# Storing weight copies from SBUF instead of a DRAM-to-DRAM copy, and reordering the early weight loads, in an attention and gated-FFN kernel

## The diff under test

Five things. The two DRAM-to-DRAM transfers go; in tile 3 all sixteen query/key blocks are stored in float16 from their SBUF buffers as they land, tiles 2 to 4 read float32 and tiles 5 to 7 the copy. The raw quarters of pairs 9 and 10 (blocks 18 to 21) are stored in tile 0, with pair 11, and tile 1 loads blocks 18 to 23 as float16 quarters from there; so in tile 0 the loads that overwrite those blocks wait for their stores. The down-weight loads of tile 0 come after the gate/up load of the same block, two for each of blocks 0 to 5 and then one for each of blocks 6 to 17. At the start of tile 1 two loads of x (`xt_load(4)` and `xt_load(5)`) move from ahead of the form stores to between the first six of them and the last three. Two loads of tile 7 move a little later. The semaphores' counts follow.

```diff
--- before.py
+++ after.py
@@ -67,13 +67,14 @@
 AFTER.update({9 + 14 * r + at: [8 + 3 * r + n] for r in range(3) for n, at in enumerate((1, 4, 12))})
 AFTER.update({9 + 14 * (3 + r) + at: [17 + 2 * r + n] for r in range(2) for n, at in enumerate((1, 12))})
 
-GU_BEFORE = [0, 4, 8] + [19 + 9 * (t - 3) for t in range(3, NT)]
+GU_BEFORE = [0, 4, 9] + [20 + 9 * (t - 3) for t in range(3, NT)]
 
 FORM_SEQ = [11] + list(range(11))
 FORM_SET = {j: (n + 1) % 2 if j == 11 else (j + 1) % 2 for n, j in enumerate(FORM_SEQ)}
 FORM_NTH = {j: 1 if j == 11 else j // 2 + 1 + (j + 1) % 2 for j in FORM_SEQ}
 HALF_FORMS = {0: {22: (11, 0), 23: (11, 1)}, 2: {2 * j - 1 + half: (j, half) for j in range(11) for half in range(2)}}
-RAW_AFTER = {0: {7: [11]}, 1: {0: [0], 1: [1], 2: [2], 3: [3, 4], 4: [5, 6], 5: [7], 6: [8], 7: [9, 10]}}
+RAW_SEQ = [9, 10, 11] + list(range(9))
+RAW_AFTER = {0: {7: [9, 10, 11]}, 1: {0: [0], 1: [1], 2: [2], 3: [3, 4], 4: [5, 6], 5: [7], 6: [8]}}
 SUMS_AFTER = {0: {7: [11]}, 2: {1: [0], 2: [1], 3: [2, 3], 4: [4, 5], 5: [6], 6: [7], 7: [8, 9, 10]}}
 
 THETA = 10000.0
@@ -229,7 +230,7 @@
     wo16_d = nc.dram_tensor("wo16_d", [128, 8192], F16).ap()
     wgf_d = nc.dram_tensor("wgf_d", [NLOAD, 128, 2048], F16).ap()
     wa21_d = nc.dram_tensor("wa21_d", [NPR, 128, 1024], F16).ap()
-    wqk16_d = nc.dram_tensor("wqk16_d", [8, 128, 1040], F16).ap()[:, :, 0:1024]
+    wqk16_d = nc.dram_tensor("wqk16_d", [16, 128, 1024], F16).ap()
     cst = {k: nc.inline_tensor(v, "c_" + k).ap() for k, v in _host_tables().items()}
 
     with ExitStack() as top:
@@ -285,7 +286,7 @@
                  "rope_c", "rope_s", "rope", "mask", "rec", "nrm", "r1", "bn1", "ag1", "y", "h",
                  "r2", "bn2", "ag2", "fin", "carry", "m_mm", "m_ad", "used", "hform", "hsum", "wform", "wsum7",
                  "w2_mm", "x1_mm", "x6_mm", "z7_mm", "x5_mm", "z4_mm", "x3_mm", "p1", "p7", "u2", "a_last", "a_rest",
-                 "c11", "c22", "c21", "ty", "sform", "fst0", "fst1", "raw_st0", "raw_st1", "wo0", "wo1", "wo2", "wo3", "wo_st", "wqk_st", "warm",
+                 "c11", "c22", "c21", "ty", "sform", "fst0", "fst1", "raw_st0", "raw_st1", "wo0", "wo1", "wo2", "wo3", "wo_st", "wqk_st0", "wqk_st1", "wqk_st2", "warm",
                  "form_st", "out_st2", "y1", "tail6", "tail3", "aside0", "aside1", "aside2"]
         names += [f"{n}{i}" for n in ("gu_ld", "qk_ld") for i in range(3)]
         names += [f"{n}{i}" for n in ("rot", "xt_ld", "out_st") for i in range(2)]
@@ -416,9 +417,9 @@
                 return (g0_home[hc], g0_ld[hc], 16) if hc < 12 else (gu[hc % 3].ap(), gu_ld[hc % 3], 16 * (hc // 3 - 3))
             h = hc % HOMES
             if t == 1:
-                return home[h], gu_ld[h] if h < 3 else wo_ld[h - 3], 16 * ((GU_BEFORE[1] if h < 3 else 0) + hc // HOMES + 1)
+                return home[h], gu_ld[h] if h < 3 else wo_ld[h - 3], 16 * ((GU_BEFORE[1] if h < 3 else 0) + hc // HOMES + 1 + (hc >= 18))
             if t == 2:
-                return home[h], gu_ld[h] if h < 3 else wo_ld[h - 3], 16 * ((GU_BEFORE[2] + 3 if h < 3 else 3) + 2 * (hc // HOMES + 1))
+                return home[h], gu_ld[h] if h < 3 else wo_ld[h - 3], 16 * ((GU_BEFORE[2] + 3 if h < 3 else 3 + (h > 3)) + 2 * (hc // HOMES + 1))
             if hc % 9 >= 3:
                 return gx_home[hc % 9 - 3], G[f"gx{hc % 9 - 3}"], 16 * (hc // 9 + 1)
             return gu[hc % 9].ap(), gu_ld[hc % 9], 16 * (GU_BEFORE[t] + 3 + hc // 9 + 1)
@@ -432,20 +433,25 @@
             h, k = n % HOMES, t - STRASSEN[0]
             if h < 3:
                 return home[h], gu_ld[h], 16 * (GU_BEFORE[t] + 3 + n // HOMES + 1)
-            return home[h], wo_ld[h - 3], 16 * (9 + 6 * k + n // HOMES + 1)
+            return home[h], wo_ld[h - 3], 16 * (9 + (h > 3) + 6 * k + n // HOMES + 1)
 
         def load_used(t, n):
 
             j, m = ENTRIES[2 * n + 1]
             return PART_MM[m], pair_no(t, j) + 1
 
+        def qk_stored(i):
+
+            return G[f"wqk_st{i % 3}"], 16 * (i // 3 + 1)
+
         def sums_done(j):
 
             return G["sform"], 4 * FORM_SEQ.index(j) + 4
 
         def raw_stored(j):
 
-            return raw_st[FORM_SET[j]], 64 * FORM_NTH[j]
+            n = RAW_SEQ.index(j)
+            return raw_st[n % 2], 64 * (n // 2 + 1)
 
         def gate_up_done(t):
 
@@ -1849,11 +1855,13 @@
 
             def qk_load(t, i):
                 n = 16 * (t - 2) + i
-                if n == 8:
-                    e.wait_ge(G["wqk_st"], 32)
+                if t == 4 and i >= 3:
+                    e.wait_ge(*qk_stored(i - 3))
+                if t == 5 and i < 3:
+                    e.wait_ge(*qk_stored(13 + i))
                 if n >= 3:
                     e.wait_ge(G["qk_mm"], 32 + n - 2)
-                e.dma_start(out=qk[n % 3], in_=wqk_d[i] if i < 8 else wqk16_d[i - 8]).then_inc(qk_ld[n % 3], 16)
+                e.dma_start(out=qk[n % 3], in_=wqk_d[i] if t <= 4 else wqk16_d[i]).then_inc(qk_ld[n % 3], 16)
 
             def gu_load(t, hc):
 
@@ -1864,6 +1872,8 @@
                     e.wait_ge(G["u_mm"], HC * plain(t) + hc - 8)
                 elif t == 1 and hc < 3:
                     e.wait_ge(G["u_mm"], HC - 2 + hc)
+                    if hc == 0:
+                        e.wait_ge(*raw_stored(10))
                     if hc:
                         e.wait_ge(*sums_done(11))
                         e.wait_ge(*raw_stored(11))
@@ -1880,13 +1890,15 @@
                 elif hc >= 15:
 
                     e.wait_ge(G["u_mm"], hc - 2)
+                    if hc >= 21:
+                        e.wait_ge(*raw_stored((hc - 3) // 2))
                 elif hc == 14:
                     e.wait_ge(G["r1"], 8)
                 else:
 
                     e.wait_ge(G["qk_mm"], 32)
                 dst, loaded, _ = block_of(t, hc)
-                if t == 2:
+                if t == 2 or t == 1 and hc >= 18:
                     j = hc // 2
                     if hc % 2 == 0:
                         e.wait_ge(*raw_stored(j))
@@ -1922,8 +1934,8 @@
                 for s in range(3 * nth, 3 * nth + 3):
                     if s < 3 and t <= STRASSEN[0]:
                         e.wait_ge(G["u_mm"], HC * (t - 1) + 22 + s)
-                        if s == 0:
-                            e.wait_ge(*(raw_stored(10) if t == 2 else sums_done(10)))
+                        if t == 3 and s == 0:
+                            e.wait_ge(*sums_done(10))
                     elif s < 3:
                         e.wait_ge(*load_used(t - 1, NLOAD - HOMES + s))
                     else:
@@ -1947,6 +1959,8 @@
                     e.dma_start(out=four(wform_d[g]), in_=wd3[:, 4 * g:4 * g + 4, 0:512]).then_inc(G["form_st"], 16)
                     e.dma_start(out=four(wform_d[3 + g]),
                                 in_=wd3[:, KC + 4 * g:KC + 4 * g + 4, 512:1024]).then_inc(G["form_st"], 16)
+                xt_load(4)
+                xt_load(5)
                 for g in range(3):
                     e.wait_ge(G["wsum7"], g + 1)
                     e.dma_start(out=wform_d[6 + g], in_=aside[g]).then_inc(G["form_st"], 16)
@@ -1996,24 +2010,21 @@
             g0_loads(10, 12)
             for hc in range(HC):
 
-                if hc < 12:
-                    wd_load(2 * hc)
-                    wd_load(2 * hc + 1)
                 if 3 <= hc < 6:
                     gu_load(0, 9 + hc)
                 elif 12 <= hc < HC - 3:
                     gu_load(0, hc + 3)
-                if hc == HC - 4:
-                    for a in (0, 4):
-                        e.dma_start(out=wqk16_d[a:a + 4], in_=wqk_d[8 + a:12 + a]).then_inc(G["wqk_st"], 16)
+                if hc < 6:
+                    wd_load(2 * hc)
+                    wd_load(2 * hc + 1)
+                elif hc < 18:
+                    wd_load(6 + hc)
             for t in range(1, NT):
                 nxt = t + 1 < NT
                 k = t - 2
                 if t == 1:
                     gu_load(t, 0)
                     e.wait_ge(G["s_mm"], 16 * t + 1)
-                    xt_load(4 * t)
-                    xt_load(4 * t + 1)
                     form_stores()
                     e.wait_ge(G["form_st"], 16 * 9)
                     x16_load(t + 1, 0)
@@ -2032,14 +2043,10 @@
                     xt_load(4 * t + 1)
                     ring_forms(t, 1)
                     if t == 2:
-                        e.wait_ge(*raw_stored(9))
-                        e.wait_ge(*raw_stored(10))
+                        e.wait_ge(*raw_stored(8))
                     elif t == 3:
                         e.wait_ge(*sums_done(10))
                     wo_load()
-                    if not nxt:
-                        gx_load(5)
-                        gx_load(6)
                     if nxt:
                         e.wait_ge(G["m_mm"], use_of(k, 1, 0))
                         e.wait_ge(G["hform"], 8 * k + 5)
@@ -2047,6 +2054,9 @@
                             qk_load(t + 1, i)
```

(24 more changed lines are left out.)

## What the kernel has to compute

```python
qkv = x @ W_qkv                      # 16 heads of 64, rotary on q and k
# windows of 128, each looks at itself and one window back, causal
attn = softmax(where(mask, -max, bq @ bk.T))
x = layernorm(x + (attn @ bv) @ W_out)
gate = x @ (w_gate / 127).T          # HIDDEN = 3072, int32 weights
up   = x @ (w_up / 127).T
h = silu(gate) * up
x = layernorm(x + h @ (w_down / 127).T)
```

## The kernel as it stood

| what | value |
|---|---|
| time, median of 3 runs | 1549.58 us (1549.08 to 1636.59) |
| the profiled execution | 1555.91 us, span 1554.4 us on its slowest core |
| spans of all cores | 1538.5 to 1554.4 us |
| TensorE matmul busy | 1476.9 us (95%) |
| mean granted TensorE clock, slowest core | 0.986 |
| DMA queue of GpSimd / of SyncE, share of 16 engines | 72.2% / 11.5% |
| moved by DMA | 331.29 MB |

### One profiled run, no edit

How to read it: one execution, slowest core, us unless ns; L and a number is a source line. 1 busy time by engine, 2 the same in 40 slices (tenths; PEclk the granted TensorE clock), 3 DMA queues, 4 the chain that set the end, 5 groups by cost and what they waited for, 6 DMA issues and landing times.

```text
span 1554.4 us, 29178 instructions; the slowest of 8 cores (1538.5 to 1554.4 us)
## 1 busy us (share of the span) xinstructions
PE 1476.9 (95%) x10135; PEld 840.7 (54%) x10196; DVE 848.1 (55%) x1476; ACT 581.9 (37%) x869; POOL 333.9 (21%) x617
## 2 busy tenths in 40 slices
PE   6899999697999999999999999999999999999997
PEld 2444445343445444446774577656775577745443
DVE  0763137343358565675547745586456755576325
ACT  1642234231133322434444444535445344434210
POOL 7002113011021331212313122212322122221100
PEclk9999999898999999999999999999999999999999
DMA  9999988999968897879869788697887798596951
GB/s 145 198 195 174 145 118 241 192 208 220 244 203 222 205 273 247 229 205 264 284 199 274 186 266 278 186 268 195 279 273 203 174 288 270 186 273 135 180 145 55
DMA packets 121374, 331.29 MB, mean 213 GB/s; under 512 B 16400, under 2 KB 24720, under 8 KB 119568
## 3 DMA queue, kind: packets, MB, share of 16 engines
q0 software_dynamic: 88784, 268.47, 72.2%
q1 hardware_dynamic: 32448, 60.95, 11.5%
HBM read 347.71 MB, written 50.86 MB: 256 GB/s over the span
## 4 chain that ended last, share of the span: by engine, by line
PE 79%; DMA 13%; issue 3%; DVE 2%; SPq 1%; ACT 1%; POOL 1%; DVEq 0%; ACTq 0%; POOLq 0%
PE sc L815 19%; PE sc L865 15%; PE dn L687 13%; PE dn L555 8%; PE dn L772 6%; PE pvb L865 4%; PE dn L562 3%; DMA turn<-turn 3%; DMA y_fm<-wform_d 3%; PE pvb L555 2%; PE sc L555 2%; DMA qk_all<-wqk_d 2%; PE sc L603 1%; PE pvb L562 1%; PE pvb L624 1%
## 5 line engine op out<-in xcount | busy, mean ns | idle before, releaser
L1058 ACT ACTIVATE work<-sc,consts 128x1024 f16<-128x1024 f32 x112 | 129.4, 1200 | 187.9 <-PE sc L603 187.8
L1500 DVE TENSOR_TENSOR h_sb<-work,sc 128x512 bf16<-128x512 bf16 x94 | 64.6, 687 | 214.8 <-PE sc L815 197.7
L815 PE MATMUL sc<-y_fm,gu 128*128 128x512 f16 (+2 forms) x736 | 160.1, 375 | 6.5 <-DVE h_sb L1500 4.4
L687 PE MATMUL dn<-wd,h_sb 128*128 128x512 bf16 x541 | 127.3, 383 | 6.9 <-issue 2.4
L1107 ACT ACTIVATE work<-sc,consts 128x512 bf16<-128x512 f32 x94 | 64.5, 687 | 180.2 <-PE sc L815 180.1
L555 PE MATMUL dn<-x,qk_all 128*128 128x512 f16 x512 | 120.9, 379 | 0.0
L815 PEld LDWEIGHTS sc<-y_fm,gu 128*128 128x128 f16 x736 | 71.4, 99 | 91.3 <-issue 12.4
L772 PE MATMUL dn<-wo,work 128*128 128x512 f16 x496 | 113.2, 379 | 4.6 <-issue 2.3
L1856 POOL DMA_DIRECT2D qk_all<-wqk_d x96 | 53.3, 557 | 246.7 <-PE sc L555 102.5
L687 PEld LDWEIGHTS dn<-wd,h_sb 128*128 128x128 bf16 x576 | 54.3, 98 | 65.7 <-issue 5.6
L1283 DVE TENSOR_TENSOR work<-work,mask 128x1024 f16<-128x1024 f16 x112 | 75.5, 688 | 24.5 <-ACT work L1058 24.4
(11 more groups left out here) (300 smaller groups left out, 2621.3 us busy)
## 6 DMA issues: line engine op xcount, KB each, us to landing
wo<-wgf_d POOLq DMA_DIRECT2D x96, 512.0 KB, 5.7
gu<-wgf_d POOLq DMA_DIRECT2D x72, 512.0 KB, 5.6
gu<-wform_d POOLq DMA_DIRECT2D x57, 512.0 KB, 10.4
qk_all<-wqk_d POOLq DMA_DIRECT2D x96, 256.0 KB, 6.1
gu<-wgu_d POOLq DMA_DIRECT2D x33, 512.0 KB, 10.8
turn<-turn SPq DMA_DIRECT2D x224, 64.0 KB, 5.2
out_tm<-r SPq DMA_DIRECT2D x24, 512.0 KB, 6.8
x<-wform_d POOLq DMA_DIRECT2D x24, 512.0 KB, 9.8
```

Of the source, the lines that this page charges most:

```text
L687: mm = e.matmul(out=bank(product_bank(k, i)), lhsT=h_form(k, m, pair)[:, c, :], rhs=rhs, start=(c == 0 and m in (2, 6, 7)), stop=(c == KC ...
L815: mm = e.matmul(out=bank(b0 + part)[:, w0 * 128:w1 * 128], lhsT=wt[:, dc // 4 * 1024 + part * 512 + dc % 4 * 128:][:, 0:128], rhs=y_fm[:, ...
L1058: e.activation(out=pt_of(t, u), in_=sc[:, sb0:sb0 + 1024], func=AF.Exp, bias=consts[:, 0:1], scale=consts[:, 5:6]).then_inc(G["exp"], 1)
L1500: e.tensor_tensor(out=h_sb[:, hc * TILE:(hc + 1) * TILE], in0=a_sb[hc % 2], in1=bank(gu_bank(t, hc) + 1), op=ALU.mult).then_inc(G["h"], 1)
```

## A guess before measuring

The prediction took the kernel to wait for weights around the change. Its terms, +14 (tile 0's end), -15 (wait before tile 2's projections), -2 (tile 1) and +2 (tile 3), gave -1 us: 1550 us, range 1535 to 1568.

## Timing with the edit

The kernel needs nearly the same time, 0.32% more.

The changed kernel took 1554.49 us (median of 17 runs) where the kernel before took 1549.58 us (median of 17). The ratio is 1.0032, 95% interval 1.0022 to 1.0042: slower by about 5 us, within the 2% and inside the predicted range, but not nothing.

The account below looks back on a forecast made before the run.

Parts of the forecast that it names:

- Tile 3, said to cost 2 us: In tile 3, the sixteen stores of query/key blocks were to cost about 2 us.
- The end of tile 0, said to be 14 us later: Last blocks of tile 0: loads waiting for stores, less a little slack and lighter down-weight traffic, end it 14 us later.
- The first link: End of tile 0: block 19 lands (9.3 us), its pair is stored (9), so block 21's load is about 10 us late.
- the second link: End of tile 0: block 23's load hangs on pair 10's store and so on block 21, another 10 us of delay.
- The 12.7 us wait ahead of tile 2's projections: TensorE's wait for query/key weights was to go, its chain some 15 us shorter, with about 2 us of low clock.
- Tile 1, said to win 2 us more: Inside tile 1, half-size loads and fewer stores against eight wider query/key loads: 2 of an 8.1 us wait gained.
- The chain at the end of tile 0: Blocks 21 and 23 of tile 0 load only after pairs 9 and 10 are stored, each some 10 us late.
- The forecast of -1 us: Whole kernel: +14 - 15 - 2 + 2 = -1 us, hence no change; chance 0.86 of staying within 2%.
- the strongest way to slower: Tile 0's store-before-load chain costs 25 us, tile 3's stores delay gate/up loads 15 more: 1582 us; slower by over 2%: 0.07.

## Looking back

### Why the prediction was right, and where its terms were off

A tile is 512 tokens, worked in turn (0 to 7); a block is one of the 24 slices of the gate/up weights, a pair two of them. The prediction was no change: a later end of tile 0 (+14 us) against a wait removed ahead of tile 2's projections (-15), a little in tile 1 (-2) and a little in tile 3 (+2). The kernel became 0.32% slower (interval 0.22 to 0.42%), 1554.49 for 1549.58 us.

**The main cause of the loss is the query/key copy's traffic in tiles 2 and 3.** The copy was a burst of two DRAM-to-DRAM transfers in tile 0; now eight of the sixteen blocks are read in float32 instead of float16 for the projections made in tiles 1, 2 and 3, and tile 3 stores sixteen blocks. With that traffic left out of tiles 2 and 3 alone, the kernel took 0.9999 times the kernel before (0.9979 to 1.0019), and on the same chip the whole change took 1.0057 (1.0027 to 1.0087), 7.9 us more by their medians. In tile 3 the gate/up loads land in 10.8 and 11.5 us instead of 5.3 and 5.7, the DMA share in the stretch 755 to 800 goes from 0.83 to 1.01, and TensorE, which had no gap there, loses 2.3 of 45 us. The Trainium skill, "DMA: Bandwidth & Descriptors", section "Issuing engines are not separate DMA queues", says that transfers started by different engines run on the same 16 DMA engines and interleave. The doubled landing times, with SyncE's stores among GpSimd's loads, agree with that. But the trace shows a second way: GpSimd, issuing in order, waits for a block's store before it loads that buffer again, up to 8.9 us at a time on the slowest core and 22.8 to 40.7 us a core in tile 3, and then issues the held-back gate/up loads at once. No run takes one of the two away without the other.

The cause is not the copy's move as such. Moved alone, with nothing else changed, it came out even, 1.0001 (0.9975 to 1.0028): the wait that it removes pays for the traffic that it adds. Which of the other parts tips the whole change into a loss is not shown.

**Tile 3, said to cost 2 us: right in size.** It is 2.8 and 2.6 us longer in two traces of the changed kernel against two of the one before. The prediction gave no way for it; the waits of GpSimd for the stores are one.

**Tile 2 was left out of the sum.** The wider query/key loads were counted in tile 1 only, although the projections of tile 3, made in tile 2, read them as well. Tile 2 is 2.3 and 5.0 us longer, and 0.5 us longer with the copy's traffic left out. TensorE does not wait for the wider loads themselves. It waits at the end of a chain that the changed kernel's trace shows on core 4 (chain of waits, 540 to 565: start, duration, what):

```profile
545.26 14.87 DMA wgf_d<-work
...
560.23 0.10 DVE xt L1585
...
562.84 0.69 DVE h_sb L1506
...
563.77 1.44 PE sc L821 x3
```

The store of a pair's weight sums takes 14.87 us to land; VectorE waits for it before it writes the next sums, comes late to a block's gate product, and TensorE waits for that. Over the cores TensorE waited 2.4 and 4.4 us for VectorE there in two traces, 0.98 and 0.83 us before, and 0.95 us with the copy's traffic left out; VectorE waited 11.7 and 12.5 us for such stores, 5.3 and 4.9 before, and 7.2 with the traffic left out. The stores are not slower in general (median to landing 8.1 and 8.8 us, 8.0 before), so why those that matter come late is not shown.

**The end of tile 0, said to be 14 us later: right mechanism, too large.** It is 10.1 us later (11.3 in the second trace, against a second trace of the kernel before). The loads of blocks 21 and 23 do wait for the stores of blocks 18 to 21: on the slowest core GpSimd idles 13.21 and 12.30 us, ended by such a store. The first link was sized right: block 21 was to be asked for some 18 us after block 19 instead of 8.6, and it was, 19.4 us in the mean of the cores. The term that was mis-sized is the second link, "another 10" of delay: block 23 followed block 21 after 12.5 us instead of 8.6, 4 us late. On the slowest core block 21 landed in 6.9 us, where block 19 had taken 10.3, and a quarter's store in 3.2 to 4.4 us, where 9 were estimated (6.3 to 6.9 in the first link). The DMA share was 0.73 to 0.76 there from 195 to 230, and 0.98 to 1.00 before, beside the DRAM copy, from 205 to 245.

**The 12.7 us wait ahead of tile 2's projections, said to go: right.** On the mean core 12.0 us were waited there and none are now. With the copy alone moved, 0.6 us were left, so the DRAM-to-DRAM transfers, which took 21.5 and 31.2 us to land, had made that wait; the reordering of stores and x loads had little left to gain. The low clock behind it went too: from 232 to 330 the granted clock was 0.93 to 0.95 before and is 1.00 on every core.

**Tile 1, said to win 2 us more: wrong.** Its middle waits 12.1 us a core, 11.1 before: 11.3 for query/key loads where it was 6.7, and 0.8 for VectorE where it was 4.4. The six half-size loads come in its last third, and the eight wider query/key loads ahead of them. In all tile 1 is 15.1 and 13.6 us shorter, where 17 were forecast.

**Tiles 4 to 7 were left out too, and they gain.** Together they take 3.1 and 2.4 us less than before. The new copy holds all sixteen blocks in float16, where the old one held eight, so the projections of tiles 5 to 7 read fewer bytes. In the run without the copy's traffic, which reads these blocks at the old widths, the gain is gone (735.7 us, 736.0 and 735.8 before).

**The chain at the end of tile 0 is not shown to decide the time, nor excluded.** With pairs 9 and 10 stored in tile 1 again, tile 0 ended 9.2 us sooner than in the changed kernel and tile 1 only 0.6 us sooner, and the kernel still took 1.0021 times the kernel before (1.0002 to 1.0040). But the extra stores and wide loads then stand in tile 1, where the DMA share from 230 to 430 was 0.93 to 0.99 over the cores, 0.87 to 0.90 in the changed kernel. With the chain shortened by free buffers, tile 0 ended 3.5 us sooner and tile 1 at the same time as in the first trace of the changed kernel, 2.4 us sooner than in the second. That kernel took 0.9998 (0.9975 to 1.0021), lower than the changed kernel's ratio in another set of runs, and its trace shows no stage in which that would have been won. The two were not run side by side, so this stays open.

So the sum by the first pair of traces is +10.1 - 15.1 + 2.3 + 2.8 - 3.1 = -3.0 us, by the second pair +11.3 - 13.6 + 5.0 + 2.6 - 2.4 = +2.9 us. Both lie under the timed loss of 5 us: the two traced executions of the kernel before took 1555.91 and 1561.32 us, 6.3 and 4.0 above the medians of their sets, and those of the changed kernel were 2.7 and 0.3 below. The traces place the terms; they do not add up to the timed loss. The forecast of -1 us was near partly by luck: its two large terms were too large on either side, a loss in tile 2 and a gain in tiles 4 to 7 were both missing, and the sign came out wrong. The 1582 us given for the strongest way to slower do not follow from its own terms: 25 in place of 14, and 15 more in tile 3, make +25 us, some 1575.

### What to carry to other kernels

Ask of a copy that is made once not how many bytes it moves but in which stage they stand: here a stage with TensorE full and a DMA share of 0.83 lost 2.3 us of 45 when the copy came into it. Ask also what has to wait for its stores: a small ring that must be stored before it is refilled holds up every later load of an engine that issues in order, here by up to 8.9 us at a time on the slowest core. Until a narrow copy exists, every stage that reads it reads the wide one, so count each of these stages, and count the later stages that it spares. And a microsecond won ahead of a stage that is full of transfers may not last: look at where the stage ends, not at where it begins.

### What the runs showed that was not expected

Two DRAM-to-DRAM transfers of 1 MB each (as float16) took 21.5 and 31.2 us to land and made a wait of 12.0 us a core some 75 us after their issue. A store of 256 KB from SBUF took 18.0 us in the median beside them, and 4.4 us in the median in the same stretch once they were gone.

The second trace of the kernel before agreed with the first within 0.3 us in the mean begin of attention of tiles 1 to 4, whereas the two of the changed kernel differ by 1.2, 2.5, 5.2 and 5.5 us. They come from different sets of runs, so whether the fuller DMA engines make the stages vary or the chip does was not settled.
